# Moving six patch products and the last additions of two slices' weights from VectorE to GpSimd

## What was changed

GpSimd makes the products of the pairs 11, 14, 19, 22, 27 and 30, into two buffers of its own, and VectorE the other 26 into its three. For slices 2 and 4 GpSimd also makes the last two additions of the weights (800 and 400 elements a partition). The convolution of slice 3 starts one pair earlier (after pair 7 instead of 8), that of slice 4 three pairs earlier (13 instead of 16), and with them the steps of these slices' weights. Semaphores follow: TensorE waits for the engine that made the product, and the weights of slices 2 to 4 are announced by one semaphore of their own.

```diff
@@ -81,7 +81,11 @@
 BN_EPS = 1e-5
 FAR = float(REACH)
 FAR1 = float(REACH1)
-CONV_FROM = {3: 8, 4: 16}
+CONV_FROM = {3: 7, 4: 13}
+POOL_FROM = 2
+POOL_ADDS = (2, 4)
+POOL_PAIRS = (11, 14, 19, 22, 27, 30)
+POOL_PRODS = 2
 OPS_AT = {0: {1: range(0, 5)}, 1: {1: range(5, 12)}, 3: {2: range(0, 5)}, 4: {2: range(5, 9)}, 5: {2: range(9, 10)},
           6: {2: range(10, 12)}}
 OPS_AT.update({CONV_FROM[m] + 5 + k: {m: ops} for m in (3, 4)
@@ -230,6 +234,7 @@
 
         samples1 = xc_all[:, Q * PT * P:Q * PT * P + BLOCKS1 * GPIX]
         wprod = [sb(f"wprod{k}", [P, PAIR * WIN * C]) for k in range(WPRODS)]
+        pool_prod = [sb(f"pool_prod{k}", [P, PAIR * WIN * C]) for k in range(POOL_PRODS)]
 
         samples = [flat[:, 0:BLOCKS1 * GPIX].rearrange("p (s n) -> p s n", s=BLOCKS1) for flat in (shared, samples1)]
 
@@ -314,6 +319,10 @@
         win_summed = sem("win_summed")
         ysumT_copied = sem("ysumT_copied")
         y_mm = sem("y_mm")
+        squares = sem("squares")
+        halves_added = sem("halves_added")
+        window_weights = sem("window_weights")
+        pool_weighed = sem("pool_weighed")
         far_in = sem("far_in")
         far_turned = sem("far_turned")
         far_known = sem("far_known")
@@ -416,6 +425,44 @@
 
             return table_bank[m % len(table_bank)][:, 0:len(FILLS[m]) * 2 * P].rearrange("p (n q c) -> p n q c", q=Q, c=C)
 
+        OWN_PAIRS = [r for r in range(NPAIR) if r not in POOL_PAIRS]
+
+        def product_of(r):
+
+            if r in POOL_PAIRS:
+                return pool_prod[POOL_PAIRS.index(r) % POOL_PRODS]
+            return wprod[OWN_PAIRS.index(r) % WPRODS]
+
+        def wait_product(eng, r):
+
+            if r in POOL_PAIRS:
+                eng.wait_ge(pool_weighed, POOL_PAIRS.index(r) + 1)
+            else:
+                eng.wait_ge(win_used, OWN_PAIRS.index(r) + 1)
+
+        def product_terms(r):
+
+            n, i, jp, t = place(r)
+            m, first = slice_of(n, i)
+            at = win[:, n // 2, t * WPIX:t * WPIX + 1]
+            taps = bass.AP(at.tensor, at.offset, [at.ap[0], [WPIX, PAIR], [C, WIN], [1, C]])
+            w = ((i - first) * TT + 2 * jp) * WIN
+            weights = wwgt[:, m % 2, w:w + PAIR * WIN].rearrange("p (k n) -> p k n", k=PAIR).unsqueeze(3).broadcast_to(
+                [P, PAIR, WIN, C])
+            return product_of(r).rearrange("p (k n c) -> p k n c", k=PAIR, c=C), taps, weights
+
+        def tap_squares(m):
+
+            T = TT * (SLICES[m][2] - SLICES[m][1])
+            return hats_of[m > 0][:, 0:4 * T].rearrange("p (t s) x y -> p t s (x y)", s=4)
+
+        def weights_used(eng, m):
+
+            before = sum(2 * (i1 - i0) for _, i0, i1 in SLICES[:m - 1])
+            eng.wait_ge(win_used, sum(r < before for r in OWN_PAIRS))
+            if any(r < before for r in POOL_PAIRS):
+                eng.wait_ge(pool_weighed, sum(r < before for r in POOL_PAIRS))
+
         def column_rows(k):
 
             return xcol.rearrange("p (s r c) -> p r s c", s=SLOTS, c=C)[:, TT * k:TT * (k + 1), :, :]
@@ -535,6 +582,40 @@
             pool.wait_ge(pads_zero, PADS["power"])
             invert(1, 0)
             invert(2, 1)
+
+            def add_weights(m):
+
+                n = POOL_ADDS.index(m) + 1
+                T = TT * (SLICES[m][2] - SLICES[m][1])
+                taps = tap_squares(m)
+                pool.wait_ge(squares, n)
+                nc.gpsimd.tensor_tensor(taps[:, :, 0:2, :], taps[:, :, 0:2, :], taps[:, :, 2:4, :],
+                                        ALU.add).then_inc(halves_added, 1)
+                weights_used(pool, m)
+                pool.wait_ge(halves_added, n)
+                nc.gpsimd.tensor_tensor(wwgt[:, m % 2, 0:T * WIN].rearrange("p (t n) -> p t n", n=WIN),
+                                        taps[:, :, 0, :], taps[:, :, 1, :], ALU.add).then_inc(window_weights, 1)
+
+            def weigh_pair(r):
+
+                n, i = place(r)[:2]
+                pool.wait_ge(win_in[windows_of(r)], 32)
+                pool.wait_ge(window_weights, slice_of(n, i)[0] + 1 - POOL_FROM)
+                k = POOL_PAIRS.index(r)
+                if k >= POOL_PRODS:
+                    pool.wait_ge(win_summed, POOL_PAIRS[k - POOL_PRODS] + 1)
+                product, taps, weights = product_terms(r)
+                nc.gpsimd.tensor_tensor(product, taps, weights, ALU.mult).then_inc(pool_weighed, 1)
+
+            add_weights(2)
+            for r in POOL_PAIRS:
+                if r >= 24:
+                    break
+                weigh_pair(r)
+            add_weights(4)
+            for r in POOL_PAIRS:
+                if r >= 24:
+                    weigh_pair(r)
 
             near = is_near(pool)
 
@@ -923,13 +1004,13 @@
                 c, jp = r // 2, r % 2
                 if jp == 0 and c >= 2:
                     pe.wait_ge(ysumT_copied, c - 1)
-                pe.wait_ge(win_used, r + 1)
+                wait_product(pe, r)
                 for k in range(PAIR):
                     t, at = 2 * jp + k, k * WIN * C
                     for q, a in enumerate(cuts):
                         m = min(P, WIN * C - a)
                         last = nc.tensor.matmul(sum_bank[c % 2][0:m, t * P:(t + 1) * P],
-                                                wprod[r % WPRODS][:, at + a:at + a + m], idn[:], start=(q == 0),
+                                                product_of(r)[:, at + a:at + a + m], idn[:], start=(q == 0),
                                                 stop=(q == len(cuts) - 1), is_transpose=True)
                 last.then_inc(win_summed, 1)
 
@@ -1440,35 +1521,38 @@
                         side[:, 0:N, :], side[:, 0:N, :], own.unsqueeze(2).broadcast_to([P, N, SIDE]), ALU.mult))
                 elif k == 9:
                     dve.wait_ge(chain[0], made["hat"])
-                    made["hats"] = mark(nc.vector.tensor_tensor(
+                    if m > POOL_FROM:
+                        dve.wait_ge(window_weights, m - POOL_FROM)
+                    ins = nc.vector.tensor_tensor(
                         square, side[:, N:2 * N, :].unsqueeze(3).broadcast_to([P, N, SIDE, SIDE]),
-                        side[:, 0:N, :].unsqueeze(2).broadcast_to([P, N, SIDE, SIDE]), ALU.mult))
-                elif k == 10:
+                        side[:, 0:N, :].unsqueeze(2).broadcast_to([P, N, SIDE, SIDE]), ALU.mult)
+                    if m in POOL_ADDS:
+                        ins.then_inc(squares, 1)
+                    else:
+                        made["hats"] = mark(ins)
+                elif k == 10 and m not in POOL_ADDS:
                     dve.wait_ge(chain[0], made["hats"])
                     made["hats"] = mark(nc.vector.tensor_tensor(taps[:, :, 0:2, :], taps[:, :, 0:2, :],
                                                                 taps[:, :, 2:4, :], ALU.add))
-                elif k == 11:
+                elif k == 11 and m not in POOL_ADDS:
                     if m >= 2:
-                        dve.wait_ge(win_used, sum(2 * (i1 - i0) for _, i0, i1 in SLICES[:m - 1]))
+                        weights_used(dve, m)
                     dve.wait_ge(chain[0], made["hats"])
-                    made["wwgt"] = mark(nc.vector.tensor_tensor(
-                        wwgt[:, m % 2, 0:T * WIN].rearrange("p (t n) -> p t n", n=WIN), taps[:, :, 0, :],
-                                                                taps[:, :, 1, :], ALU.add))
+                    ins = nc.vector.tensor_tensor(wwgt[:, m % 2, 0:T * WIN].rearrange("p (t n) -> p t n", n=WIN),
+                                                  taps[:, :, 0, :], taps[:, :, 1, :], ALU.add)
+                    if m < POOL_FROM:
+                        made["wwgt"] = mark(ins)
+                    else:
+                        ins.then_inc(window_weights, 1)
 
             def weigh_windows(r):
 
-                n, i, jp, t = place(r)
-                m, first = slice_of(n, i)
                 dve.wait_ge(win_in[windows_of(r)], 32)
-                if r >= WPRODS:
-                    dve.wait_ge(win_summed, r + 1 - WPRODS)
-                at = win[:, n // 2, t * WPIX:t * WPIX + 1]
-                taps = bass.AP(at.tensor, at.offset, [at.ap[0], [WPIX, PAIR], [C, WIN], [1, C]])
-                w = ((i - first) * TT + 2 * jp) * WIN
-                nc.vector.tensor_tensor(
-                    wprod[r % WPRODS].rearrange("p (k n c) -> p k n c", k=PAIR, c=C), taps,
-                    wwgt[:, m % 2, w:w + PAIR * WIN].rearrange("p (k n) -> p k n", k=PAIR).unsqueeze(3).broadcast_to(
-                        [P, PAIR, WIN, C]), ALU.mult).then_inc(win_used, 1)
+                d = OWN_PAIRS.index(r)
+                if d >= WPRODS:
+                    dve.wait_ge(win_summed, OWN_PAIRS[d - WPRODS] + 1)
+                product, taps, weights = product_terms(r)
+                nc.vector.tensor_tensor(product, taps, weights, ALU.mult).then_inc(win_used, 1)
 
```

(9 more changed lines are left out.)

## The computation

```python
def _L0_conv_ref(bev, offset_w, offset_b, weight_w, weight_b, proj_w, bn_gamma, bn_beta):
    offsets = conv2d(bev, offset_w, offset_b)                 # 2*K maps, K = 4
    attn = jax.nn.softmax(conv2d(bev, weight_w, weight_b), axis=1)
    gx, gy = base_x + dx_n, base_y + dy_n                     # each pixel, moved by its offset
    sampled = grid_sample_border(bev, gx, gy)                 # bilinear, 4 corners
    aggregated = jnp.einsum('bkhwd,bkhw->bdhw', sampled, attn)
    y = conv2d(aggregated, proj_w)                            # 1x1
    ...                                                       # batch norm, gelu

x = x + _L0_conv_ref(_gn(x), ...)
x = x + _L1_conv_ref(_gn(x), ...)
```

## The kernel as it stood

| | us |
|---|---|
| time, median of 3 runs | 190.65 (190.2 to 191.07) |
| the profiled execution: its time | 191.47 |
| its span (slowest core, core 2) | 189.6 |
| spans of the 8 cores | 186.4 to 189.6 |
| busy TensorE / VectorE / ScalarE / GpSimd | 153.4 / 142.7 / 46.1 / 30.4 |
| VectorE in the 32 patch products | 57.2 (1819 ns each) |
| TensorE in their 448 matmuls | 61.6, after 10.8 of idle time, 10.4 of it ended by a product |

### One profiled run, no edit

The page is one execution under the profiler, slowest core; times in us unless marked ns, Lnnn a source line. Parts: engine busy times, 40 slices in busy tenths (PEclk is TensorE's granted clock), DMA queues, the critical chain, the costliest instruction groups (busy, mean ns, idle before and its releaser), DMA issues.

```text
span 189.6 us, 3153 instructions; the slowest of 8 cores (186.4 to 189.6 us)
## 1 busy us (share of the span) xinstructions
PE 153.4 (81%) x1280; PEld 100.2 (53%) x1281; DVE 142.7 (75%) x242; ACT 46.1 (24%) x93; POOL 30.4 (16%) x34
## 2 busy tenths in 40 slices
PE   7248855999999958999499975899799976898681
PEld 2132444768665846759388762476335533343471
DVE  1324999999988999589999915767687899997620
ACT  3005330601113510145102133534513610111110
POOL 2010000040000000000000001100653556554300
PEclk9999997557999996999969999699999999999968
DMA  6999999991000000000000000016101110110200
GB/s 154 231 324 297 353 337 317 332 329 57 0 0 3 0 0 0 3 6 0 0 3 0 0 3 2 0 56 179 28 28 31 42 42 28 31 42 29 61 3 22
DMA packets 6619, 15.99 MB, mean 84 GB/s; under 512 B 821, under 2 KB 3382, under 8 KB 6471
## 3 DMA queue, kind: packets, MB, share of 16 engines
q1 hardware_dynamic: 5543, 13.81, 22.9%
q0 software_dynamic: 768, 1.57, 2.9%
q10 hardware_dynamic: 288, 0.35, 1.0%
HBM read 14.49 MB, written 1.23 MB: 83 GB/s over the span
## 4 chain that ended last, share of the span: by engine, by line
PE 56%; DVE 28%; DMA 6%; issue 4%; ACT 3%; SPq 0%; POOL 0%; DVEq 0%
PE ps_x L931 22%; DVE wprod L1468 10%; DMA xc<-in_conv_x 6%; PE ps_pair L895 4%; PE ps_pair L1050 4%; PE ps_later L1050 3%; PE ps_raw L1031 3%; PE ps_x L1063 3%; DVE vlast L1361 3%; DVE vprod L1443 3%; PE ps_later L794 2%; PE ps_x L1072 2%; DVE vprod L1448 1%; PE ps_x L1066 1%; PE ps_raw L858 1%
## 5 line engine op out<-in xcount | busy, mean ns | idle before, releaser
L931 PE MATMUL ps_x<-early,wprod 128*128 128x128 f32 (+1 forms) x448 | 61.6, 299 | 10.8 <-DVE wprod L1468 10.4
L931 PEld LDWEIGHTS ps_x<-early,wprod 128*128 128x128 f32 (+1 forms) x448 | 54.6, 148 | 20.3 <-issue 10.1
L1468 DVE TENSOR_TENSOR wprod<-win,wwgt 128x1600 f32<-128x1600 f32 x32 | 57.2, 1819 | 0.2
L643 ACT ACTIVATE ysumT<-ps_x 128x512 f32<-128x512 f32 x16 | 9.6, 597 | 53.8 <-PE ps_x L931 53.8
L522 POOL TENSOR_TENSOR aff<-mv,power 128x1 f32<-128x1 f32 x4 | 3.7, 936 | 117.3 <-DVE mv L1223 117.3
L528 POOL DMA_INDIRECT got<-table,idx x12 | 13.0, 1084 | 19.1 <-DMA table<-xc 10.8
L528 POOL DMA_INDIRECT win<-table,idx x12 | 12.3, 1026 | 9.9 <-DMA win<-table,idx 5.3
L895 PE MATMUL ps_pair<-xc,wscaled 128*32 128x512 f32 (+1 forms) x96 | 13.1, 646 | 0.6 <-DMA xc<-in_conv_x 0.6
L1050 PE MATMUL ps_pair<-win 64*64 64x352 f32 x96 | 9.8, 479 | 2.7 <-ACT win L710 1.3
L1063 PE MATMUL ps_x<-early,vprod 128*128 128x128 f32 x48 | 7.4, 295 | 4.1 <-DVE vlast L1369 3.0
L1050 PE MATMUL ps_later<-win 64*64 64x352 f32 x96 | 9.8, 477 | 0.4 <-DVE vlast L1361 0.2
(11 more groups left out here) (178 smaller groups left out, 180.6 us busy)
## 6 DMA issues: line engine op xcount, KB each, us to landing
win<-in_win_x SPq DMA_DIRECT2D x6, 640.0 KB, 16.8
xc<-in_conv_x SPq DMA_DIRECT2D x1, 2112.0 KB, 20.0
win<-in_win_x SPq DMA_DIRECT2D x6, 320.0 KB, 18.6
xc<-in_conv_x SPq DMA_DIRECT2D x1, 1280.0 KB, 10.8
later<-in_later SPq DMA_DIRECT2D x2, 622.0 KB, 23.6
xc<-in_conv_x SPq DMA_DIRECT2D x1, 768.0 KB, 14.6
raw_ahead<-in_x SPq DMA_DIRECT2D x1, 516.0 KB, 14.9
table<-xc SPq DMA_DIRECT2D x1, 468.0 KB
```

The source lines that it names most:

```text
L643: nc.scalar.activation(ysumT[:, c % SUMS, :], sum_bank[c % 2], ACT.Copy).then_inc(ysumT_copied, 1)
L931: last = nc.tensor.matmul(sum_bank[c % 2][0:m, t * P:(t + 1) * P], wprod[r % WPRODS][:, at + a:at + a + m], idn[:], start=(q == 0), stop=( ...
L1468: nc.vector.tensor_tensor(wprod[r % WPRODS].rearrange("p (k n c) -> p k n c", k=PAIR, c=C), taps, wwgt[:, m % 2, w:w + PAIR * WIN].rearran ...
```

## Forecast, written ahead of the run

The prediction took VectorE and GpSimd, taking turns at SBUF in layer 0, as the bound: 66 us of shared time against 62, some 2 us given back, some 3 us for waits and clock, net 5 us more: 195.5 us, range 183 to 202.

## Timing with the edit

The edit cost 5.0% of the run time.

| | before | after |
|---|---|---|
| time, median, us | 190.86 | 201.11 |
| ratio | | 1.0496 (95% interval 1.0441 to 1.0551) |
| the profiled execution: its time, us | 191.47 | 199.37 |
| its span, us | 189.6 (core 2) | 197.5 (core 1) |

A forecast was written before the change was run, and what follows sets the result against it.

The forecast's parts named there:

- The lock, in both directions: Layer 0's patch sums: VectorE's product waits while GpSimd's runs, as GpSimd's one-element operation waited, 2.08 us instead of 0.57.
- The price of a moved product: GpSimd's six products in layer 0: an estimated 3.3 us each against VectorE's 1.8, costing 1.5 us each, 9 us for six.
- the moved additions: Weight additions moved to GpSimd in layer 0: taking turns with VectorE, they cost about 1 us.
- The sum: Layer 0, 47 to 109 us: 56.1 + 10 gives 66 us of shared time against 62; net 5 us more.
- 3 us for waits and clock: Layer 0's patch sums: waits and a fallen clock, as GpSimd takes early products ahead of more urgent ones, cost some 3 us.
- 2 us given back by small operations: Layer 0's patch sums: small operations that overlap between the two engines give back some 2 us.
- The other side: Layer 0: GpSimd's products overlap VectorE's, TensorE alone bounds the stage, 183 us; a faster kernel was given 0.37.
- the 8.6 us of gaps and slow clock: TensorE in layer 0's patch sums: 5.8 us of gaps and about 2.8 us of clock that could be won.

## Afterwards

### Why the direction was right and the size was not

**The main cause.** GpSimd's operation that reads SBUF and VectorE's product, which reads two operands from it, do not run at once. One waits for the whole of the other: VectorE's products that had to wait for one of GpSimd's took 4.5 us instead of 1.8. With everything of the change in place but GpSimd's six products replaced by fills, which take as long (two of 1.43 us each) and read nothing, the kernel took 187.05 us, 0.9805 (0.9751 to 0.9858) of the kernel before; with the products it took 201.11 us, 1.0496 of it. So the six products' reads alone make 6.9 points of the ratio, some 13 us, and turn a gain of 2% into a loss of 5%. When GpSimd multiplied data of a tile that VectorE doesn't read, VectorE's products still waited (up to 5.2 us, for a GpSimd product that was longer itself), so it is not that both read the same tiles. The earlier convolutions alone gave 0.9957, the additions with them 1.0012, the products with them but without the additions 1.0334.

The Trainium skill ("SBUF — State Buffer", "Who interferes with whom") says that whichever of the two issues first gets the shared pair for the whole instruction, that a VectorE instruction with two SBUF inputs contends with a GpSimd instruction that reads SBUF, and that one that only writes leaves it alone. The traces agree with the last two: VectorE waited 2.7 us for a product of GpSimd's and GpSimd 1.6 us for one of VectorE's, and four products beside fills took 7.02 us. They agree with the first but for one row: an addition of GpSimd's with about 0.8 us of work of its own began at 43.54 us, together with a product of VectorE's, and took 4.33 us, as it waited for that product and for the next, which had begun later.

**The lock, in both directions: right.** The prediction took it from one operation of GpSimd's on one element, which had taken 2.08 instead of 0.57 us behind a product of VectorE's, and assumed the same the other way round. It is so: 4.5 us for five of VectorE's products that take 1.8 us alone, and 2.86 us for a small operation that takes 0.24 us alone.

**The price of a moved product: too high.** The prediction had 3.3 us for GpSimd's product and 1.5 us lost for each, 9 us for six, and 1 us for the moved additions. The product takes 2.89 us when it has not to wait, and a turn 2.7 us; as a product of VectorE's takes 1.74 us from start to start, about 1.0 us is lost for each, some 6 us for six. The additions cost VectorE nothing: it waited 2.8 us for them, and was spared 3.1 us. In the stretch from the first product to the last statistics VectorE's busy time grew by 5.0 us, not by 10.

**The sum: this step failed.** It set 66 us of work for VectorE and GpSimd together against the 62 us between 47 and 109 us, of which VectorE was busy for 56.1, and so let VectorE's 5.9 idle us in it take up most of the extra work; with 3 us for waits and clock and 2 us given back by small operations that was 5 us net, 195.5 us. On balance nothing was taken up. VectorE's idle time in the stage grew by 4.4 us (11.0 to 15.4), beside the 5.0 us of busy time, and that is the 9.4 us. The forecast came out too low although its extra busy time was twice too high: the two errors worked against each other, which is luck. The small operation that met a product of GpSimd's gave nothing back either, it waited 2.6 us.

Most of the new idle time, 3.9 of 4.4 us, lies at the end, where VectorE waits for TensorE's last sums: 8.29 us instead of 4.42. Ahead of that VectorE's waits for TensorE did shrink, from 4.8 to 2.1 us, but 2.9 us of waits for ScalarE's part of the next weights (1.8 us of them are there with the earlier convolutions alone) and 0.8 us of waiting for a GpSimd addition came in their place. The end is late because GpSimd's turns came right behind a slice's weights (at 48.0, 71.1 and 97.7 us), where TensorE had next to no products in stock: it idled 3.8, 4.3 and 5.1 us behind these three, and 20.1 instead of 10.8 us in all ahead of its sums. It sums the pairs in order, and then found the products 27 to 31 ready one after the other, so that it ended 7.0 us behind VectorE's last product instead of 3.1 us.

**What the time of the turns costs.** When GpSimd had to wait until TensorE had summed the pair four before, the kernel took 196.92 us, 1.0271 (1.0130 to 1.0411) of the kernel before. Nearly half of the loss (2.2 of 5.0%, with intervals that just don't overlap) is thus not the turns' length but their early place; the prediction had named that, and priced it, with the clock, at 3 us. The clock had no part: it was granted at 0.90 in this stage, 0.89 before, on the profiled cores.

**The other side.** The prediction's alternative, both engines at once and TensorE as the only bound, gave 183 us. The fills show how far that goes: 187.05 us. Of the 8.6 us of gaps and slow clock that it wanted back, 2% of the time or 3.7 us came; TensorE still idled 10.9 us ahead of its sums of VectorE's products. From the first product to the last statistics VectorE was busy for 71.6 us with the fills, 10.9 us less than before the change, and yet that stretch was only 3.6 us shorter (89.95 against 93.52 us): most of what VectorE is spared here doesn't reach the time.

### What to carry to other kernels

Work that reads SBUF, moved from VectorE to GpSimd, is not done beside VectorE's operations on two SBUF operands but between them; only work that just writes was. Before moving a product, look for an operation of GpSimd's in the trace that starts just behind one of VectorE's: if it takes as long as VectorE's has still to run, the two take turns, and the moved work costs its full, longer time. If it must be moved, don't let it begin long before its turn: in this kernel an engine that worked ahead took its turns from the work that was wanted first. And look at who waits for whom before you count an engine's idle time as room for more work.

### What the hardware showed unexpectedly

- Where both engines had products queued, the turns alternated, one whole instruction each, and the wait is counted into the instruction (4.35 and 4.46 us on GpSimd, 4.50 and 4.51 us on VectorE). It isn't always so: the GpSimd addition at 43.54 us (400 elements, 4.33 us) let two products of VectorE's pass, which took 1.81 us each, and did so in each of the five profiled kernels that have it.
- A tensor_scalar of VectorE's on 32 elements, with one such input and a single value a partition, was held as well: 2.86 us behind a product of GpSimd's, 1.42 us behind a fill, 0.24 us alone. The products with two inputs were not held by fills at all. The Trainium skill ("SBUF — State Buffer", "Who interferes with whom") names tensor_scalar among the operations that can take both ports in a fast mode; both waits agree.
- GpSimd's product of 1600 elements took 2.89 us with the weights broadcast over 32 channels, and 3.58 us with two dense operands. The Trainium skill ("GPSIMD Engine Reference", "Elementwise — side-by-side cycle accounting") has 4497 ns for 2048 elements, by which 1600 are an estimated 3.5 us; the dense product (3.58 us) agrees, the broadcast one (2.89 us) is faster.
